# Three dense graph layers take the last two fifths of the nodes first

**Profile.** The page is one execution under the profiler, slowest core; times in us unless marked ns, Lnnn a source line. Parts: engine busy times, 40 slices in busy tenths (PEclk is TensorE's granted clock), DMA queues, the critical chain, the costliest instruction groups (busy, mean ns, idle before and its releaser), DMA issues.

```text
span 2560.0 us, 46154 instructions
## 1 busy us (share of the span) xinstructions
PE 2312.9 (90%) x13171; PEld 1676.7 (65%) x13171; DVE 1186.3 (46%) x4439; ACT 1273.1 (50%) x2880; POOL 1225.8 (48%) x1194
## 2 busy tenths in 40 slices
PE   6989969999997979999998897999999999977774
PEld 6989935555556974555554895766666666667763
DVE  5766623333333552333332553444444444468875
ACT  2333336666662325666665332444444444468884
POOL 6877577711115877752111777761111101067672
PEclk9999979999998988999999997999999999999998
DMA  7999838877778856887776884676666666666585
GB/s 239 321 305 346 305 130 288 296 259 254 260 249 259 264 162 231 289 282 257 254 258 234 275 265 133 230 240 200 213 205 202 209 196 211 193 201 195 176 269 163
DMA packets 363938, 609.35 MB, mean 238 GB/s; under 512 B 54443, under 2 KB 94606, under 8 KB 363690
## 3 DMA queue, kind: packets, MB, share of 16 engines
q1 hardware_dynamic: 326058, 534.29, 63.3%
q0 software_dynamic: 37632, 72.11, 9.4%
HBM read 328.73 MB, written 282.50 MB: 239 GB/s over the span
## 4 chain that ended last, share of the span: by engine, by line
PE 64%; POOL 10%; issue 7%; DVE 7%; DMA 5%; ACT 4%; SPq 2%; POOLq 0%; DVEq 0%; ACTq 0%
PE ps L984 19%; PE ps L978 18%; PE ps L1003 8%; PE ps L970 5%; PE ps L901 5%; POOL got L454 4%; POOL hd L484 4%; PE ps L992 3%; DMA z<-z_rows 3%; PE ps L946 2%; POOL z_rows L492 1%; PE ps L1057 1%; PE ps L1068 1%; DVE ystat L814 1%; ACT ystd L1161 1%
## 5 line engine op out<-in xcount | busy, mean ns | idle before, releaser
L484 POOL DMA_INDIRECT hd<-z_rows,dst_i x294 | 294.0, 1000 | 977.3 <-DMA z_rows<-z_new 895.2
L978 PE MATMUL ps<-zT,w 128*128 128x512 f32 x1176 | 562.0, 601 | 4.3 <-ACT zT L1122 4.3
L984 PE MATMUL ps<-vT,w 128*128 128x512 f32 x1176 | 553.3, 593 | 0.0
L1133 ACT ACTIVATE vT<-ps,bn_bias,bn_scale 128x512 f32<-128x512 f32 x588 | 457.2, 778 | 55.5 <-PE ps L978 16.8
L724 DVE COPY row<-ps 128x512 f32<-128x512 f32 x196 | 135.5, 692 | 626.4 <-PE ps L992 617.5
L978 PEld LDWEIGHTS ps<-zT,w 128*128 128x128 f32 x1176 | 225.4, 192 | 287.7 <-issue 280.9
L492 POOL DMA_INDIRECT z_rows<-hd,put_i x294 | 287.6, 978 | 112.3 <-issue 81.7
L901 PE MATMUL ps<-xg 128*128 128x128 f32 (+1 forms) x2352 | 317.7, 280 | 22.4 <-DMA xg<-h_rows 22.4
L901 PEld LDWEIGHTS ps<-xg 128*128 128x128 f32 (+1 forms) x2352 | 293.5, 197 | 23.3 <-DMA xg<-h_rows 23.3
L984 PEld LDWEIGHTS ps<-vT,w 128*128 128x128 f32 x1176 | 200.7, 191 | 140.5 <-issue 140.5
L970 PEld LDWEIGHTS ps<-ident,z 128*128 128x128 f32 x1176 | 146.7, 143 | 215.9 <-issue 125.2
(11 more groups left out here) (160 smaller groups left out, 3809.8 us busy)
## 6 DMA issues: line engine op xcount, KB each, us to landing
z<-z_rows SPq DMA_DIRECT2D x392, 256.0 KB
z_rows<-z_new SPq DMA_DIRECT2D x344, 256.0 KB
h_cols<-hT SPq DMA_DIRECT2D x196, 256.0 KB, 2.7
h_rows<-row SPq DMA_DIRECT2D x196, 256.0 KB, 2.9
xg<-h_rows SPq DMA_DIRECT2D x196, 256.0 KB, 3.4
got<-h_cols SPq DMA_DIRECT2D x98, 256.0 KB, 2.7
ea<-h_cols SPq DMA_DIRECT2D x98, 256.0 KB, 3.2
xg<-y_rows SPq DMA_DIRECT2D x98, 256.0 KB, 4.1
```

The costliest lines, as they stand in the source:

```text
L484: pool.indirect_dma_start(hd[:, t, :], None, rows, bass.IndirectOffsetOnAxis(dst_i[:, t:t + 1], 0), bounds_check=rows.shape[0] - 1, oob_is ...
L978: pe.matmul((psU0, psU1)[c][:, :], w1[:, c * D:(c + 1) * D], zT[n % 2][:, :], start=True, stop=True).then_inc(u_up, 1)
L984: last = pe.matmul(psH[:, :], w2[:, c, :], vT[n % 2][:, c, :], start=c == 0, stop=c == 1)
L1133: act.activation(vT[n % 2][:, c, :], (psU0, psU1)[c][:, :], ACT.Relu, bias=bn_bias[:, c:c + 1], scale=bn_scale[:, c:c + 1]).then_inc(v_up, 1)
```

**Timings so far.**

| what | value |
|---|---|
| median of 3 runs | 2565.02 us (2560.18 to 2568.65) |
| the profiled execution | 2561.86 us, span 2560.0 us |
| TensorE busy | 2312.9 us (90%) |
| GpSimd busy | 1225.8 us (48%) |
| wait of the z transposes (L970) for loads of z | 50.8 us in 16 times |
| wait of the first matmuls of an edge stage (L901) for loads of h | 22.4 us in 4 times |
| mean of a put of edge rows (L492), of a gather of dst rows (L484) | 978 ns, 1000 ns |

**Task.**

```python
# x: 50000 x 128; 12500 edges, sorted by dst = int(50000 * u**2): low ids are crowded; src uniform
h = x
h_list = [x]
for l in range(3):
    msg = relu(h[src] + edge_attr)
    z = (1 + eps[l]) * h + segment_sum(msg, dst, n)
    u = z @ W1[l] + b1[l]                      # 128 -> 256
    u = relu(batch_norm(u, gamma[l], beta[l])) # over all nodes
    h = relu(u @ W2[l] + b2[l])                # 256 -> 128
    h_list.append(h)
x = layernorm(x + concatenate(h_list, axis=1) @ lin_w + lin_b)
h = x @ W.T
out = layernorm(x + segment_sum(h[src], dst, n) + h)
```

**Modification.** The dense stages take pairs 29 to 48 first, then 0 to 28 (`ORDER`; `PLACE` is its inverse). Loads and stores of H, Z and Y0 follow that order; the last stage, which makes the output, keeps the natural one. Puts begin with chunk 10 (the eleventh) and wrap round; gathers of dst rows begin with chunk 11 and end with chunk 10; the last two chunks of that order wait tile by tile. The tables `put_need` and `reach` count in the new order, with guards for tiles on both sides of the boundary and for edges that lie elsewhere than here.

```diff
+PAIR_0 = 29
+PUT_0 = 10
+ORDER = [(g + 2 * PAIR_0) % GROUPS for g in range(GROUPS)]
+PLACE = [ORDER.index(g) for g in range(GROUPS)]
+PUT_ORDER = [(c + PUT_0) % CHUNKS for c in range(CHUNKS)]
+DST_ORDER = [(c + PUT_0 + 1) % CHUNKS for c in range(CHUNKS)]
+def put_rank(c):
+    return PUT_ORDER.index(c) // 2
+def dst_rank(l, c):
+    return DST_ORDER.index(c) // 2 if l else c // 2
...
-                sp.dma_start(z[q][:, :], Z[g]).then_inc(z_in[q], 16)
+                sp.dma_start(z[q][:, :], Z[ORDER[g]]).then_inc(z_in[q], 16)
...
-                sp.dma_start(H[l + 1][g].rearrange("p (r d) -> p r d", r=R), row[k][:, :, :]).then_inc(row_stored[k], 16)
+                sp.dma_start(H[l + 1][ORDER[g]].rearrange("p (r d) -> p r d", r=R), row[k][:, :, :]).then_inc(row_stored[k], 16)
...
-                    by_tile = c >= CHUNKS - 2
+                    by_tile = c in DST_ORDER[-2:]
...
-                for c in range(CHUNKS):
+                for c in PUT_ORDER:
                     put_rows(l, c)
-                for c in range(CHUNKS):
+                for c in DST_ORDER:
                     gather_dst(l + 1, c)
...
-                after(dve.tensor_scalar(reach[:, :], reach[:, :], 16.0, 16.0, ALU.mult, ALU.add))
+                after(dve.tensor_scalar(late[:, :], last_id[:, :], float(2 * GROUP * PAIR_0), float(PAIRS), ALU.is_lt, ALU.mult))
+                after(dve.tensor_scalar(split[:, :], first_id[:, :], float(2 * GROUP * PAIR_0), float(PAIRS), ALU.is_lt, ALU.mult))
+                after(dve.tensor_tensor(split[:, :], split[:, :], late[:, :], ALU.subtract))
+                after(dve.scalar_tensor_tensor(reach_f[:, :], reach[:, :], float(1 - PAIR_0), late[:, :], ALU.add, ALU.add))
+                after(dve.tensor_tensor(reach_f[:, :], reach_f[:, :], split[:, :], ALU.max))
+                after(dve.tensor_scalar(reach[:, :], reach_f[:, :], 16.0, None, ALU.mult))
...
-                after(dve.memset(put_need_f[:, :, :], 0.0))
-                for c in range(CHUNKS):
-                    after(dve.scalar_tensor_tensor(put_need_f[:, c % 2, :], pair_end_f[:, :], first_id[:, c * CT:c * CT + 1],
-                                                   put_need_f[:, c % 2, :], ALU.is_gt, ALU.add))
+                first = PAIRS - PAIR_0
+                after(dve.memset(put_need_f[:, :, 0:first], 0.0))
+                after(dve.memset(put_need_f[:, :, first:PAIRS], float((CHUNKS - PUT_0) // 2)))
+                for c in PUT_ORDER:
+                    pairs = slice(0, first) if c >= PUT_0 else slice(first, PAIRS)
+                    after(dve.scalar_tensor_tensor(put_need_f[:, c % 2, pairs], pair_end_f[:, pairs], first_id[:, c * CT:c * CT + 1],
+                                                   put_need_f[:, c % 2, pairs], ALU.is_gt, ALU.add))
...
                 dve.tensor_scalar(put_need[:, :, :], put_need_f[:, :, :], 1.0, float(16 * CT), ALU.max, ALU.mult).then_inc(tables, 1)
```

More of the change, by code:

```diff
@@ L134, in gnn_kernel @@
         reach = sb("reach", [1, TILES], I32)
+        reach_f = sb("reach_f", [1, TILES])
+        late = sb("late", [1, TILES])
+        split = sb("split", [1, TILES])
+        all_puts = sb("all_puts", [1, PAIRS - PAIR_0])
         out_need = sb("out_need", [1, 2, TILES], I32)
@@ L273, in load_h @@
                     sp.wait_ge(row_stored[g % 2], 16 * (PAIRS * (l - 1) + g // 2 + 1))
-                    sp.dma_start(h_in[q], H[l][g]).then_inc(x_in[q], 16)
+                    sp.dma_start(h_in[q], H[l][ORDER[g]]).then_inc(x_in[q], 16)
                 else:
@@ L304, in store_z @@
                 sp.wait_ge(z_new_up, l * GROUPS + g + 1)
-                sp.dma_start(Z[g].rearrange("p (r d) -> p r d", r=R), z_new[k][:, :, :]).then_inc(z_stored[k], 16)
+                sp.dma_start(Z[ORDER[g]].rearrange("p (r d) -> p r d", r=R), z_new[k][:, :, :]).then_inc(z_stored[k], 16)
             def store_y0(g):
@@ L341, in load_lin @@
                 sp.dma_start(hT2[k], HT[2][g]).then_inc(l_in[k], 16)
-                sp.dma_start(y0[k], Y0[g].rearrange("p (r d) -> p r d", r=R)).then_inc(l_in[k], 16)
+                sp.dma_start(y0[k], Y0[ORDER[g]].rearrange("p (r d) -> p r d", r=R)).then_inc(l_in[k], 16)
             def store_x2(g):
@@ L354, in load_x2 @@
                     sp.wait_ge(z_T, GROUPS * LAYERS)
-                sp.wait_ge(z_stored[g % 2], 16 * (PAIRS * (LAYERS - 1) + g // 2 + 1))
+                sp.wait_ge(z_stored[g % 2], 16 * (PAIRS * (LAYERS - 1) + PLACE[g] // 2 + 1))
                 sp.dma_start(z[q][:, :], Z[g]).then_inc(x2_in[q], 16)
@@ L443, in _ @@
             pool.memset(eps_c[:, :], EPS).then_inc(ident_up, 1)
-            pool.iota(pair_end[:, :], pattern=[[2 * GROUP, PAIRS]], base=2 * GROUP, channel_multiplier=0).then_inc(pair_end_up, 1)
+            after(pool.iota(pair_end[:, 0:PAIRS - PAIR_0], pattern=[[2 * GROUP, PAIRS - PAIR_0]], base=2 * GROUP * (PAIR_0 + 1), channel_multiplier=0))
+            pool.iota(pair_end[:, PAIRS - PAIR_0:PAIRS], pattern=[[2 * GROUP, PAIR_0]], base=2 * GROUP, channel_multiplier=0).then_inc(pair_end_up, 1)
             def gather_src(l, c):
@@ L469, in gather_dst @@
                 k = c % 2
-                n = l * (CHUNKS // 2) + c // 2
+                n = l * (CHUNKS // 2) + dst_rank(l, c)
                 if l:
-                    pool.wait_ge(put_done[k], 16 * CT * (n - CHUNKS // 2 + 1))
+                    pool.wait_ge(put_done[k], 16 * CT * ((l - 1) * (CHUNKS // 2) + put_rank(c) + 1))
                     pool.wait_ge(mix_up, (l - 1) * TILES + (c + 1) * CT)
@@ L488, in put_rows @@
                 k = c % 2
-                pool.wait_ge(put_done[k], 16 * CT * (l * (CHUNKS // 2) + c // 2))
+                pool.wait_ge(put_done[k], 16 * CT * (l * (CHUNKS // 2) + put_rank(c)))
                 pool.wait_ge(z_row_up, l * TILES + (c + 1) * CT)
@@ L599, in order_tables @@
                 dve.tensor_copy(pair_end_f[:, :], pair_end[:, :])
-                after(dve.memset(put_need_f[:, :, :], 0.0))
-                for c in range(CHUNKS):
-                    after(dve.scalar_tensor_tensor(put_need_f[:, c % 2, :], pair_end_f[:, :], first_id[:, c * CT:c * CT + 1],
-                                                   put_need_f[:, c % 2, :], ALU.is_gt, ALU.add))
+                first = PAIRS - PAIR_0
[5 more added lines that the diff above has]
+                                                   put_need_f[:, c % 2, pairs], ALU.is_gt, ALU.add))
+                early = PUT_0 * CT - 1
+                after(dve.tensor_scalar(all_puts[:, :], pair_end_f[:, 0:first], float(-2 * GROUP), None, ALU.add))
+                after(dve.tensor_scalar(all_puts[:, :], all_puts[:, :], last_id[:, early:early + 1], float(CHUNKS // 2), ALU.is_le, ALU.mult))
+                for k in range(2):
+                    after(dve.tensor_tensor(put_need_f[:, k, 0:first], put_need_f[:, k, 0:first], all_puts[:, :], ALU.max))
                 dve.tensor_scalar(put_need[:, :, :], put_need_f[:, :, :], 1.0, float(16 * CT), ALU.max, ALU.mult).then_inc(tables, 1)
@@ L661, in add_total @@
                 dve.wait_ge(tot_up, n + 1)
-                dve.wait_ge(dst_in[c % 2], 16 * CT * (l * (CHUNKS // 2) + c // 2 + 1))
+                dve.wait_ge(dst_in[c % 2], 16 * CT * (l * (CHUNKS // 2) + dst_rank(l, c) + 1))
                 if l == 0:
@@ L839, in w_add @@
                 dve.wait_ge(tile_sum, LAYERS * TILES + t + 1)
-                dve.wait_ge(dst_in[c % 2], 16 * CT * (LAYERS * (CHUNKS // 2) + c // 2 + 1))
+                dve.wait_ge(dst_in[c % 2], 16 * CT * (LAYERS * (CHUNKS // 2) + dst_rank(LAYERS, c) + 1))
                 dve.wait_ge(w_T, t - TS + 1 if t >= TS else 0)
@@ L896, in gram_sums @@
                 pe.wait_ge(x_in[q], 16 * (n // XS + 1))
-                parts = TAIL_P if g == GROUPS - 1 else P
+                parts = TAIL_P if (ORDER[g] if l else g) == GROUPS - 1 else P
                 for r in range(R):
@@ L1149, in relu_h @@
                     act.activation(hT[n % 2][:, :], psH[:, :], ACT.Relu, bias=b2_c[:, :]).then_inc(hT_up, 1)
-                elif g < GROUPS - 1:
+                elif ORDER[g] < GROUPS - 1:
                     act.activation(hT[n % 2][:, :], psH[:, :], ACT.Relu, bias=b2_c[:, :], accum_out=h_sums[:, g:g + 1]).then_inc(hT_up, 1)
```

**Estimate beforehand.** TensorE was taken to idle at three dense starts, waiting for GpSimd's scattered puts. A 26.8 us gain, less about 5 us for gathers and under 1 us for tables, nets about 21 us: 2544 us, range 2536 to 2553.

**Outcome.** Change in run time: -0.79%.

The changed kernel takes 2545.45 us (median of 4 runs, 2543.34 to 2546.07), against 2566.40 us of the kernel before in the same session (2560.18 to 2568.65): ratio 0.9921, 95% interval 0.9902 to 0.994. That is 21 us less. The profiled execution has a span of 2544.1 us, 15.9 us less than that of before: the two executions that were profiled lie 5 us nearer to each other than the medians do.

A forecast was written before the change was run, and what follows sets the result against it.

The forecast's parts named there:

- the shorter wait for scattered puts: Start of each dense layer: first pair waits for 14 puts instead of 21, starting 8.9 us sooner, 26.8 us in all.
- The batch norm did not eat the gain: Before dense starts: bias ready at 954.64 and 1568.78, z arriving later, about 955.8 and 1570.0, so the gain stays.
- The gathers left at the end: End of each dense layer on GpSimd: three or four dst gathers instead of two, about 5 us lost over three turns.
- The tables: Longer tables on VectorE were claimed to cost under 1 us.
- The other side: Late gathers held by several tiles and a longer low TensorE clock eat the 27 us, leaving 2570 us; no separate chance given.
- the net of 21 us: Whole kernel: gain of 26.8 us less about 5 us for gathers and under 1 us for tables, about 21 us.

**Why the prediction was right.**

The forecast was 2544 us (2536 to 2553); measured were 2545.45 us.

**The main cause** is the shorter wait for scattered puts at the start of each dense stage. TensorE had waited for z 44.0 us at the three starts; with the sparsely hit nodes first it waits 14.7 us, since the first pair of groups waits for two chunks of seven puts instead of three. With the wait for three chunks put back into the changed kernel, and all else of the new order left, the time was 2574.99 us, slower than the kernel before (ratio 1.0036), and with four chunks 2601.62 us (1.015). The new order brings little beside this start: the rest of the three dense stages became 1.7 us shorter.

**The size of the gain.** The forecast took seven puts at 1.275 us, three times, 26.8 us; the stretch from the end of the batch norm to the first transposes shrank by 29.4 us. Of the 2.6 us that were missed, 2.1 us are the order of SyncE's two waits, first for the even chunks and then for the odd ones: when the chunk that lands last is an even one, the load is issued 0.81 us after the landing, when it is an odd one 0.10 us, at each of three starts. The batch norm did not eat the gain, as said, and there is more room than was said. The forecast took the end of its bias as the limit; but in the second layer z was transposed 0.8 us before that end, and ScalarE used the bias only 3.1 us after it. The limit is TensorE's own last matmul for the batch norm, which there ends 1.24 us before z comes.

**The gathers left at the end.** Three or four were expected where there were two, 5 us in all; there were four at all three turns, 7.8 us. That they are paid in full was shown by the kernel before with seven gathers left at each turn: 21.5 us more, for 15 more gathers at 1.3 us (19.5 us).

**The tables**, the counts by which loads and gathers wait, worked out on VectorE in the first edge stage, were put at under 1 us. This step failed in its size: they grew from 7.0 us (172.3 to 179.3) to 9.4 us (174.4 to 183.8), and TensorE's wait for VectorE's row copies grew by the same 2.4 us (11.8 to 14.2). Another 10.55 us of such operations made the kernel 10.8 us slower and that wait 10.6 us longer, so the 2.4 us cost 2.4 us.

**The other side** was that late gathers and a TensorE clock that stays low for longer eat the gain. The gathers took 7.8 us of it. The clock after the starts had no net part: from the first transposes to the first matmul with the second weights the three starts changed by +2.54, -2.45 and -0.13 us.

So the net of 21 us was met partly because errors cancelled: the gain was 2.6 us larger than said, gathers and tables cost together some 4 us more. That the time came within 2 us of the forecast is in part luck. The books close a second way: with three chunks put back, what is left of the change is gathers (7.8 us) and tables (2.4 us), 10.2 us, and that run was 9.8 us slower than the kernel before.

Open remains the rest of the edge stages: 5 us of the traces' difference (7.35 less the tables' 2.4). The two profiled executions also lie 5 us nearer to each other than the medians, and without these 5 us the stretches add up to 20.8 us, the difference of the medians. That fits scatter but does not show it. About 2 us lie in the second layer, whose edge stage took 164.4 and 166.4 us in two traces of the old order and 164.6 to 166.5 us in four of the new one, so this much differs within one order. About 2 us lie before the tables of the first layer, where the change adds only one small GpSimd instruction of the setup; the tables began at 172.3 and 173.5 us in two traces of the old order and at 174.1 to 174.9 us in four of the new one. For these 2 us no run here tells scatter from a cause.

**What to carry to other kernels.**

Where a sorted scatter feeds a stage that reads its target in order, begin the reading where the fewest scattered rows fall. The wait at the start shrinks by the scatters that the first block no longer waits for, times the time of one, as long as the consumer has no other work that lasts longer; both are read from the rows just before the consumer's first instruction. Pay attention to what the new order leaves for the end: work that depends on the block stored last is paid in full when the next stage's first instruction stands behind it in the same queue. Price every added small operation by what its engine does in that stretch and not by its busy share over the span: VectorE is 47% busy here, and its tables still cost their full length.

**What was not expected of the hardware.**

After every wait at a dense start the granted clock is at the lower level, 1.2 of 2.4 GHz, and how long it stays there does not follow the length of the idle time. Windows at the starts (us, busy us of PE, PEld, DVE, ACT and POOL with their instructions, granted clock, DMA share, GB/s), kernel before:

```profile
353.00:362.00 9.00, 7.33 (x20) 3.73 (x21) 0.00 (x0) 3.62 (x6) 6.86 (x8) 0.72 0.50 172
964.00:976.00 12.00, 9.94 (x20) 4.79 (x21) 0.00 (x0) 3.88 (x6) 9.19 (x10) 0.51 0.50 164
```

and changed kernel:

```profile
349.00:361.00 12.00, 10.44 (x21) 5.16 (x22) 0.00 (x0) 4.37 (x7) 8.96 (x10) 0.52 0.46 147
956.00:965.00 9.00, 6.93 (x17) 3.35 (x18) 1.03 (x7) 3.54 (x6) 6.87 (x8) 0.70 0.62 194
```

In these two kernels the way from the first transposes to the first matmul with the second weights took 8.9 us after 19.83 us of idle time, 11.3 us after 12.14, 11.4 us after 12.03 and 11.5 us after 10.93; after 1.24 us it took 8.9 us, after 2.50 us 11.3 us. Over the 18 starts of all six traces it was 8.8 to 9.4 or 11.2 to 11.5 us, and nothing between. The shorter waits thus gave back the wait alone, and no clock (-0.04 us over the three starts).
